# Two more weight blocks multiplied by seven products: a re-planned order for ten paired blocks instead of eight

## The chip, the cores and the metric

The kernel runs on all 8 cores of one Trainium2 chip. Each core works on its own 4 of the 32 samples with the same program and the cores exchange nothing. The metric is the time on the device of the slowest core, in microseconds (us).

## The reference

The input x is (32, 128, 2048). A grouped one-dimensional convolution (4 groups, 9 taps, padding 4) is applied to it, and a term of the conditioning vector and a bias are added. The result h, read as (sample, row, 2048), goes through a feed-forward layer whose weight W is 2048 x 2048, with a low-rank part (LoRA) of four experts weighted by a softmax:

```
h   = conv(x, weight) + (cond @ c_weight.T)[:, :, None] + bias
y   = h @ W_base.T + b_base
z   = einsum('bth,erh->bter', h, lora_A[active])
al  = softmax(log(prior + EPS) + h @ router_W.T + router_b)[active]
out = x + y + sum over e of al_e * (z_e @ lora_B[active].T) * SCALING
```

Almost all arithmetic is `h @ W_base.T`: for each core 512 rows of h (4 samples of 128) by 2048 by 2048.

## The kernel before

**Split numbers.** Each float32 operand is written as a float16 "high" part and a float16 "low" part (the rest). A product is three float16 matmuls: high by high, low of the weights by high of h, and high of the weights by low of h. ScalarE (ACT) makes each high part by a scaled copy (`high_w`, `high_p`, `high_t2`), VectorE (DVE) each low part by one subtraction (`low_w`, `low_p`, `low_t2`). The scale of a block comes from a bound: ACT sums absolute values per row (`sum_w`), DVE folds them (`spread_w`), TensorE (PE) sums over partitions by a tiny matmul (`bound("w..")`), and DVE reads that sum back (`take`, in `scale_w`).

**Blocks.** W has `NOB` = 16 blocks of 128 output rows, 1 MB each, which arrive in a ring of 4 float32 slots (`raw`) by `load_w`, issued by SyncE's queue (SP). The split halves live in a ring of `WS` = 12 slots (`W16`). The first `NB` = 8 blocks are **plain**. Blocks 0 to 4 are computed in units of 256 columns, `LOW` and `HIGH` (units 0 to 4 and 5 to 9); blocks 5, 6 and 7 in units of 512 columns (10, 11, 12). A unit on PE is `unit_part(u, 0)`, `(u, 1)` and `(u, 2)`, 16 matmuls each. DVE's `leave(u)` adds its result into the output tile `xres` and frees the accumulator (`y_free`).

**Pairs.** The other blocks go two by two (pair j is blocks NB+2j and NB+2j+1) with seven half-size products instead of eight, Strassen's scheme in Winograd's form, in the order `A11, S1, S2, S4, S3, A12, A22`. A product is 24 matmuls of 256 columns. A pair needs four sums of weight halves (`add_halves`) on DVE; seven splits, where two plain blocks need four; four copies out of the accumulator on ACT (`copy_out`); three `join`s on DVE; and two `leave_pair`s in place of two `leave`s. Once for all pairs, four combinations of h are made in place (`make_t(T1..T4)`) and split (`high_t2`, `low_t2`).

**LoRA.** Beside units 7 and 8 PE computes the products `z_products` into the bank Z, DVE does `logits` and `softmax`, PE sums a bound (`bound("z")`) and turns the result (`turn`), ACT copies it (`copy_zT`), and then one matmul per block (`lora(b)`) follows. ACT moves each result to a ring of three buffers (`leave_lora`), GpSimd's queue adds it to the output in memory (`store_lora`). `lora(b)` waits for `leave_lora(b - 3)`.

**Order.** Every engine runs a written-out list, strictly in order, with semaphore waits. Pair j's `bound` for pair j+1 stands on PE directly behind `product(j, A11)`; the DVE step that it waits for (`spread_w`) stands behind all seven `low_p` of pair j; this step waits for ACT's two `sum_w`. The Z bank may be written by the z products only after the last bound in that bank has been read by DVE:

```
def z_products():
    pe.wait_ge(taken, T_AT[[k for k in SUMMED if B_BANK[k] == "Z"][-1]])
```

Bounds alternate between the banks E and Z up to `BEFORE_Z`. In the kernel before as in the changed one the last in Z is that of block 6, `w6`.

Of the kernel before, what the change touches and what calls it, by code (L numbers as in the profile page):

```python
# [31 lines left out]
NOB = O // P  # L32
# [19 lines left out]
NB = 8  # L52
# [25 lines left out]
def adaln_ffn(nc, xc, xr, tconv, ctx_w, cw, wt, ar, loraB, b_base, active, out):  # L78
    with ExitStack() as ctx:
# [257 lines left out]
        def of(ts):  # L337
# [3 lines left out]
        READY = ["c", "q", "x1", "x2", "x0", "s1", "s2", "w0", "w1", "s3", "w2", "w3", "w4", "w5", "ab", "w6", "w7", "w8", "z"]  # L341
        SUMMED = ["c", "q", "x1", "x2", "x0", "s1", "s2", "w0", "w1", "s3", "w2", "w3", "w4", "ab", "w5", "w6", "w7", "w8", "z"]
        TAKEN = ["c", "q", "x1", "x2", "x0", "s1", "s2", "w0", "w1", "s3", "w2", "w3", "w4", "ab", "w5", "w6", "w7", "w8", "z"]
        SUMS = ["x1", "x2", "ctx", "s1a", "s1b", "s2a", "s2b", "w0", "w1", "s3b", "w2", "s3a", "w3", "w4", "w5", "b", "w6", "w7",
                "w8", "w9"]
        SUMS += [f"w{b}" for b in range(NB + 2, NOB)]

        BEFORE_Z = 17
# [3 lines left out]
        READY, SUMMED, TAKEN = READY + PAIRS[1:], SUMMED + PAIRS[1:], TAKEN + PAIRS[1:]  # L352
# [15 lines left out]
        def _(sp):  # L368
# [69 lines left out]
            load_w(14)  # L438
            load_w(15)
            for b in range(NB, NOB - 1):  # L440
                store(b)
# [9 lines left out]
        def _(pool):  # L451
# [50 lines left out]
            for b in range(3):  # L502
                store_lora(b)
            for b in range(3, NB):
                store_lora(b)
# [7 lines left out]
        def _(act):  # L513
# [187 lines left out]
            high_w(6, 0)  # L701
            add_bias(6)
            high_w(6, 1)
            high_t2(T1)
            high_w(7, 0)
            sum_w(9)
            high_w(7, 1)
            add_bias(7)
            exp_logits()
            high_p(0, A11)  # L710
            copy_zT()
            high_t2(T2)
            high_p(0, S1)
            for b in range(3):
                leave_lora(b)
            high_p(0, S2)
            sum_w(10)
            high_t2(T3)
            high_p(0, S4)
            high_p(0, S3)  # L720
            sum_w(11)
            for b in range(3, 6):
                leave_lora(b)
            high_p(0, A12)
            high_p(0, A22)
            high_t2(T4)
            add_bias(8)
            add_bias(9)
            for b in range(6, NB):
                leave_lora(b)  # L730
            for j in range(NPAIR):

                n = j + 1
                if j:
                    copy_out(j - 1, A22)
# [13 lines left out]
                if j:  # L749
                    for b in pair_of(j - 1):  # L750
                        leave_lora(b)
# [8 lines left out]
        def _(dve):  # L760
# [421 lines left out]
            scale_w(6)  # L1182
            low_a()
            low_w(5, 0)
            scale_w(7)
# [3 lines left out]
            low_w(6, 0)  # L1189
            leave(6)  # L1190
            make_t(T1)
            make_t(T3)
            low_w(6, 1)
            leave(7)
            make_t(T2)
            spread_w(8)
            low_w(7, 0)
# [3 lines left out]
            scale_w(8)  # L1201
            leave(9)
            low_w(7, 1)
            scale_z()
            low_t2(T1)
            low_p(0, A11)
            add_halves(0, S1)
            add_halves(0, S2)
            low_p(0, S1)
            leave(10)  # L1210
            low_t2(T2)
            low_p(0, S2)
            make_t(T4)
# [3 lines left out]
            leave(11)  # L1217
            low_t2(T3)
            low_p(0, S3)
            spread_w(10)  # L1220
            low_p(0, A12)
            low_p(0, A22)
            low_t2(T4)
            leave(12)
            for j in range(NPAIR):

                n = j + 1
                if j:
                    leave_pair(pair_of(j - 1)[1])
# [356 lines left out]
```

## Time and profile before

| what | value |
|---|---|
| time, three runs | 217.81 us (217.18 to 217.94) |
| the profiled execution | 217.67 us, span 215.8 us |
| spans of the eight cores | 214.2 to 215.8 us, granted clock 0.996 to 1.000 |
| PE busy | 204.3 us, 95% of the span |
| DVE busy | 181.6 us, 84% |
| ACT busy | 151.9 us, 70% |
| GpSimd busy | 27.4 us, 13% |
| PE busy from 60 to 200 us | all of it |

The span runs from the first to the last instruction of the slowest core (core 2). Around it lie 1.87 us of the profiled execution's own time. The granted clock is a share of TensorE's full 2.4 GHz. In a row of instructions, "out<-in" gives the tiles, then come the shapes; what stands in square brackets is idle time ahead of the instruction and who ended it. Recorded durations of neighbours on one engine overlap a little, so the start-to-start distance in a busy stretch ("spacing") is somewhat less than the duration.

### The profile page before, as it was taken

The numbers are of one execution on the slowest core, as the hardware profiler recorded it, in microseconds if no ns is written. First come the engines' busy times: TensorE is split into PE (matmuls) and PEld (weight loads), VectorE is DVE, ScalarE is ACT, GpSimd is POOL, SyncE is SP. The second block draws the span as 40 slices with busy tenths as digits, with TensorE's granted clock in tenths as the row PEclk, the third lists the DMA queues.
The fourth block names the chain that finished last, engine by engine and source line by source line (L and its number), as shares of the span: only waits on it lengthen the run. The fifth ranks groups of instructions, "written<-read, shape, count | busy, mean of one in ns | idle before, by whom it ended". The sixth has DMA issues, their size and how long they took to land.

```text
span 215.8 us, 4721 instructions; the slowest of 8 cores (214.2 to 215.8 us)
## 1 busy us (share of the span) xinstructions
PE 204.3 (95%) x1846; PEld 167.6 (78%) x1846; DVE 181.6 (84%) x383; ACT 151.9 (70%) x219; POOL 27.4 (13%) x39
## 2 busy tenths in 40 slices
PE   0897999999999999999999999999999999999993
PEld 0786899989899889998544444788888888888882
DVE  6469998999899979998799988899989989990154
ACT  2468889998999997380267699899569968911400
POOL 4000005881000000000004004101000300200300
PEclk9999999999999999999999999999999999999999
DMA  6999996259955500625546965995683540181162
GB/s 108 284 323 330 358 297 213 59 197 242 299 194 193 197 3 0 234 61 219 172 117 191 264 151 103 228 277 139 116 290 129 66 131 3 6 139 55 6 94 97
DMA packets 11493, 35.53 MB, mean 165 GB/s; under 512 B 1584, under 2 KB 2096, under 8 KB 9328
## 3 DMA queue, kind: packets, MB, share of 16 engines
q1 hardware_dynamic: 9216, 30.47, 44.9%
q0 software_dynamic: 2256, 4.76, 13.4%
q8 instruction: 15, 0.25, 0.4%
q14 instruction: 6, 0.05, 0.1%
HBM read 27.36 MB, written 7.86 MB: 163 GB/s over the span
## 4 chain that ended last, share of the span: by engine, by line
PE 81%; DVE 8%; issue 4%; DMA 3%; ACT 2%; SPq 1%; DVEq 0%; ACTq 0%
PE Y L1382 12%; PE Y L1363 12%; PE Y L1367 12%; PE C L1285 7%; PE Y L1446 6%; PE Y L1445 6%; PE Y L1444 6%; PE C L1444 3%; PE C L1445 3%; PE C L1446 3%; DMA T<-tconv 3%; PE C L1301 3%; DVE W L855 2%; PE C L1393 2%; PE Z L1446 2%
## 5 line engine op out<-in xcount | busy, mean ns | idle before, releaser
L1363 PE MATMUL Y<-h,W 128*128 128x256 f16 (+1 forms) x208 | 55.3, 296 | 0.4 <-DVE W L855 0.4
L1367 PE MATMUL Y<-h,W 128*128 128x256 f16 (+1 forms) x208 | 55.3, 297 | 0.0
L522 ACT ACTIVATE junk<-raw 128x2048 bf16<-128x2048 f32 x16 | 30.5, 1908 | 1.3 <-DMA raw<-wt 1.1
L496 POOL DMA_DIRECT2D out<-T x14 | 12.1, 867 | 143.3 <-ACT T L598 132.0
L1285 PE MATMUL C<-T,xh 128*128 128x256 f16 (+1 forms) x336 | 29.3, 246 | 0.8 <-DVE xh L819 0.3
L1382 PE MATMUL Y<-h,W 128*128 128x256 f16 (+1 forms) x208 | 29.9, 297 | 0.0
L1285 PEld LDWEIGHTS C<-T,xh 128*128 128x128 f16 x336 | 26.3, 98 | 3.4 <-DVE xh L819 0.8
L1444 PE MATMUL Y<-xf,W 128*128 128x256 f16 x96 | 26.2, 273 | 0.0
L1446 PE MATMUL Y<-xf,W 128*128 128x256 f16 x96 | 26.2, 273 | 0.0
L1445 PE MATMUL Y<-xf,W 128*128 128x256 f16 x96 | 26.2, 272 | 0.0
L1363 PEld LDWEIGHTS Y<-h,W 128*128 128x128 f16 x208 | 20.3, 97 | 7.5 <-DVE W L855 0.6
L1382 PEld LDWEIGHTS Y<-h,W 128*128 128x128 f16 x208 | 20.0, 98 | 7.4
L1367 PEld LDWEIGHTS Y<-h,W 128*128 128x128 f16 x208 | 20.3, 97 | 6.7
L855 DVE SCALAR_TENSOR_TENSOR W<-raw,ws,W 128x1024 f16<-128x1024 f32 x16 | 20.4, 1280 | 1.2 <-ACT W L567 1.1
L861 DVE SCALAR_TENSOR_TENSOR W<-raw,ws,W 128x1024 f16<-128x1024 f32 x16 | 20.3, 1276 | 0.7 <-ACT W L575 0.7
L575 ACT ACTIVATE W<-raw,ws 128x1024 f16<-128x1024 f32 x16 | 17.7, 1152 | 3.2 <-DVE ws L774 3.1
L567 ACT ACTIVATE W<-raw,ws 128x1024 f16<-128x1024 f32 x16 | 18.2, 1137 | 0.1
L598 ACT ACTIVATE T<-C,linv 128x128 f32<-128x128 f32 x56 | 15.2, 386 | 1.6 <-PE C L1393 1.3
L590 ACT COPY cx<-Y 128x256 f32<-128x256 f32 x11 | 4.1, 369 | 14.8 <-PE Y L1446 14.5
L522 ACT ACTIVATE junk<-xf 128x1032 bf16<-128x1032 f32 (+1 forms) x8 | 8.0, 1001 | 5.5 <-DMA xf<-xc 5.4
L606 ACT ACTIVATE xres<-xres,biasT 128x512 f32<-128x512 f32 x16 | 11.0, 732 | 0.0
L1336 PE MATMUL Z<-A,h 128*128 128x72 f16 x64 | 10.7, 193 | 0.0
(191 smaller groups left out, 453.5 us busy)
## 6 DMA issues: line engine op xcount, KB each, us to landing
raw<-wt SPq DMA_DIRECT2D x16, 1024.0 KB, 8.0
xres<-xr SPq DMA_DIRECT2D x16, 256.0 KB, 5.4
out<-xres SPq DMA_DIRECT2D x15, 256.0 KB, 3.4
xf<-xc SPq DMA_DIRECT2D x7, 516.0 KB, 11.1
out<-T POOLq DMA_DIRECT2D x14, 256.0 KB, 5.9
T<-tconv SPq DMA_DIRECT2D x2, 384.0 KB, 7.4
xf<-xc SPq DMA_DIRECT2D x2, 258.0 KB, 6.4
out<-xres SPq DMA_DIRECT2D x2, 128.0 KB, 1.8
```

Source lines behind the costliest of these rows:

```text
L522: nc.scalar.activation(junk[:, 0:n], x, ACT.Abs, scale=times, accum_out=col).then_inc(x_sum, 1)
L567: nc.scalar.activation(w16(2 * b + half, 0), raw_half(b, half), ACT.Copy, scale=ws[:, b:b + 1]).then_inc(w_hi, 1)
L575: nc.scalar.activation(w16(half_no(j, k), 0), pair_half(j, k), ACT.Copy, scale=ws[:, b:b + 1]).then_inc(w_hi, 1)
L855: nc.vector.scalar_tensor_tensor(out=w16(no, 1), in0=raw_half(b, half), scalar=ws[:, b:b + 1], in1=w16(no, 0), op0=ALU.mult, op1=ALU.subtr ...
L861: nc.vector.scalar_tensor_tensor(out=w16(no, 1), in0=pair_half(j, k), scalar=ws[:, b:b + 1], in1=w16(no, 0), op0=ALU.mult, op1=ALU.subtrac ...
L1285: mm = nc.tensor.matmul(o[:, lo:hi_, :], x[:, gi, j:j + 2 * P - 1:2], T16[:, wp, g, s * P:s * P + (hi_ - lo) * CG], start=first and gi == ...
L1363: nc.tensor.matmul(o, w0, hh, start=kb == 0, stop=False)
L1367: nc.tensor.matmul(o, w1, hh, start=False, stop=False)
L1382: my = nc.tensor.matmul(o, w16(2 * b + kb // HKB, 0)[:, kb % HKB * P:(kb % HKB + 1) * P], hl, start=False, stop=kb == KB - 1)
L1444: nc.tensor.matmul(o, w0, high, start=first and r == 0, stop=False, skip_group_check=not first)
L1445: nc.tensor.matmul(o, w1, high, start=False, stop=False, skip_group_check=not first)
L1446: mp = nc.tensor.matmul(o, w0, low, start=False, stop=r == R - 1, skip_group_check=not first)
```

## The change

`NB` becomes 6: blocks 6 and 7 are paired too, so there are five pairs and eleven units. All sums of halves stay on DVE. The lists of all engines are written anew from about unit 5 on. The core of it:

```
-NB = 8
+NB = 6
-        BEFORE_Z = 17
+        BEFORE_Z = 16
@@ SP
             load_res(7)
-            load_w(10)
             for b in range(5):
                 store(b)
                 load_res(b + NX)
+            load_w(10)
             load_w(11)
-            for b in range(5, 7):
+            for b in (5, 6):
                 store(b)
                 load_res(b + NX)
             load_w(12)
-            load_w(13)
             store(7)
             load_res(7 + NX)
+            load_w(13)
+            store(8)
+            store(9)
             load_w(14)
             load_w(15)
@@ ACT, behind add_bias(5)
+            high_t2(T1)
+            high_p(0, A11)
+            high_p(0, S1)
+            exp_logits()
+            add_bias(6)
+            add_bias(7)
+            high_t2(T2)
+            high_p(0, S2)
+            sum_w(9)
+            copy_zT()
+            high_p(0, S4)
+            high_p(0, S3)
+            high_p(0, A12)
+            copy_out(0, A11)
+            high_t2(T3)
+            copy_out(0, S1)
+            high_p(0, A22)
+            copy_out(0, S2)
+            high_t2(T4)
+            high_p(1, A11)
+            high_p(1, S1)
+            for b in range(3):
+                leave_lora(b)
+            for k in (S2, S4, S3, A12, A22):
+                high_p(1, k)
+            for b in range(3, NB):
+                leave_lora(b)
+            for b in pair_of(1):
+                add_bias(b)
+            for b in pair_of(2):
+                sum_w(b)
+            for j in range(1, NPAIR):
@@ DVE, behind stage(7)
+            low_h(8)
+            low_h(7)
             spread_w(6)
-            low_h(8)
-            spread_w(7)
-            low_h(7)
             scale_ab()
             scale_w(5)
             leave(4)
             bias_logits()
-            scale_w(6)
             low_a()
             low_w(5, 0)
-            scale_w(7)
             leave(5)
             low_b()
             low_w(5, 1)
-            low_w(6, 0)
+            make_t(T1)
+            scale_w(6)
             leave(6)
...
+            add_halves(0, S1)
+            low_p(0, A11)
             make_t(T3)
+            make_t(T2)
             leave(7)
+            low_p(0, S1)
             logits()
             softmax()
             leave(8)
+            low_t2(T1)
             leave(9)
             scale_z()
             add_halves(0, S2)
+            low_p(0, S2)
             low_t2(T2)
             add_halves(0, S4)
             add_halves(0, S3)
             low_p(0, S4)
+            make_t(T4)
+            spread_w(8)
+            low_p(0, S3)
+            scale_w(8)
             low_t2(T3)
             low_p(0, A12)
+            leave(10)
             low_p(0, A22)
             low_t2(T4)
+            join(0, S4)
+            join(0, S3)
+            add_halves(1, S1)
+            add_halves(1, S2)
+            low_p(1, A11)
+            low_p(1, S1)
+            join(0, A12)
+            leave_pair(pair_of(0)[0])
+            add_halves(1, S4)
+            add_halves(1, S3)
+            for k in (S2, S4, S3, A12, A22):
+                low_p(1, k)
+            spread_w(10)
+            for j in range(1, NPAIR):
@@ PE, behind unit 4
-            unit_part(5, 0)
+            unit(5)
+            unit_part(6, 0)
             bound("w6")
-            unit_part(5, 1)
-            bound("w7")
-            unit_part(5, 2)
-            unit(6)
+            unit_part(6, 1)
+            unit_part(6, 2)
             z = z_products()
             unit(7, z)
             unit(8, z)
-            unit_part(9, 0)
-            bound("w8")
-            unit_part(9, 1)
-            unit_part(9, 2)
+            unit(9)
             unit_part(10, 0, beside={4: lambda: bound("z")})
             unit_part(10, 1, beside={12: turn})
             unit_part(10, 2)
             first_loras()
-            unit(11)
-            for l in range(3, 6):
-                lora(l)
-            unit(12)
-            for l in range(6, NB):
-                lora(l)
             for j in range(NPAIR):
                 for k in range(NPROD):
                     product(j, k)
                     if k == A11 and j < NPAIR - 1:
                         bound(PAIRS[j + 1])
+                    if j == 0 and k == A12:
+                        for l in range(3, NB):
+                            lora(l)
```

The bodies of the loops over j from 1 on are what they were.

## Rows read from the trace of the kernel before

**Rows 1.** The waits of PE over the span: total us, times, longest us.
```profile
PE E_ L1268 <- DVE bm L1008: 3.8, 1, 3.8
PE Y L1363 <- DVE W L855: 0.4, 1, 0.4
```

**Rows 2.** The chain that ended last, on PE: start us, us.
```profile
115.03 0.22 PE Y L1363
...
125.39 0.65 PE C L1393 x3
...
157.88 0.24 PE C L1393
...
176.71 0.24 PE C L1393
```

**Rows 3.** The timeline of PE: start us, us, instruction.
```profile
84.27 0.20 PE L1336 MATMUL Z<-A,h 128*128 128x72 f16 x1
...
96.57 1.91 PE L1382 MATMUL Y<-h,W 128*128 128x256 f16 x16
...
103.61 0.38 PE L1363 MATMUL Y<-h,W 128*128 128x512 f16 x1
...
157.69 0.17 PE L1265 MATMUL E_<-bm,ones 128*128 128x1 bf16 x1
```

**Rows 4.** The timeline of DVE, 81 to 108 us.
```profile
81.94 2.34 DVE L1080 SCALAR_TENSOR_TENSOR B<-wide,abs_,B 32x2048 f16<-32x2048 f32 x1
...
87.50 2.28 DVE L884 TENSOR_TENSOR xf<-xf 128x2048 f32<-128x2048 f32 x1
...
105.97 0.16 DVE L770 TENSOR_SCALAR zq<-E_ 128x4 int32<-128x4 int32 x1 [0.26 <-PE E_ L1268]
...
107.72 2.28 DVE L899 TENSOR_TENSOR xh<-xf,xh 128x2048 f16<-128x2048 f32 x1
```

**Rows 5.** The timeline of DVE in pair 0, 139 to 156 us.
```profile
139.54 0.16 DVE L770 TENSOR_SCALAR wi<-E_ 128x1 int32<-128x1 int32 x1 [0.58 <-PE E_ L1266]
...
140.11 1.22 DVE L869 TENSOR_TENSOR wide<-raw 128x1024 f32<-128x1024 f32 x1
...
144.90 1.27 DVE L861 SCALAR_TENSOR_TENSOR W<-raw,ws,W 128x1024 f16<-128x1024 f32 x1
...
149.69 0.41 DVE L907 TENSOR_TENSOR cx<-C,cx 128x256 f32<-128x256 f32 x1
...
153.08 0.21 DVE L912 TENSOR_SCALAR yinv<-hu,wu 128x4 f32<-128x4 f32 x1
...
154.38 1.28 DVE L861 SCALAR_TENSOR_TENSOR W<-raw,ws,W 128x1024 f16<-128x1024 f32 x1
155.58 0.24 DVE L780 STREAM_TRANSPOSE btT<-bt 128x64 f32<-128x64 f32 x1
```

**Rows 6.** The timeline of ACT, 89 to 154 us.
```profile
89.81 1.90 ACT L582 CAST xh<-xf 128x2048 f16<-128x2048 f32 x1 [4.67 <-DVE xf L884]
...
102.72 1.15 ACT L575 ACTIVATE W<-raw,ws 128x1024 f16<-128x1024 f32 x1 [3.07 <-DVE ws L774]
...
128.28 3.18 ACT L598 ACTIVATE T<-C,linv 128x128 f32<-128x128 f32 x12
...
135.15 1.41 ACT L606 ACTIVATE xres<-xres,biasT 128x512 f32<-128x512 f32 x2
...
151.68 1.91 ACT L522 ACTIVATE junk<-raw 128x2048 bf16<-128x2048 f32 x1
```

**Rows 7.** The timeline of PE on core 0: its last matmul.
```profile
210.99 0.27 PE L1446 MATMUL Y<-xf,W 128*128 128x256 f16 x1
```

**Rows 8.** Stretches of core 0: width, busy us of PE, PEld, DVE, ACT, GpSimd, then granted clock, DMA share, GB/s.
```profile
213.50:214.00 0.50, 0.00 (x0) 0.00 (x0) 0.00 (x0) 0.00 (x0) 0.00 (x0) 0.58 0.32 107
214.00:214.50 0.50, 0.00 (x0) 0.00 (x0) 0.00 (x0) 0.00 (x0) 0.00 (x0) 0.50 0.00 0
```

**Rows 9.** DMA issues of weight blocks: KB each, median us from issue to landing.
```profile
raw<-wt SPq DMA_DIRECT2D x16, 1024.0 KB, 8.0
```

More of the change, by code:

```diff
@@ L434, in _ @@
             load_w(12)
-            load_w(13)
             store(7)
             load_res(7 + NX)
+            load_w(13)
+            store(8)
+            store(9)
             load_w(14)
             load_w(15)
-            for b in range(NB, NOB - 1):
+            for b in range(10, NOB - 1):
                 store(b)
@@ L501, in _ @@
             gather_b()
-            for b in range(3):
-                store_lora(b)
-            for b in range(3, NB):
+            for b in range(NB):
                 store_lora(b)
@@ L700, in _ @@
             add_bias(5)
-            high_w(6, 0)
+            high_t2(T1)
+            high_p(0, A11)
+            high_p(0, S1)
+            exp_logits()
             add_bias(6)
-            high_w(6, 1)
-            high_t2(T1)
-            high_w(7, 0)
+            add_bias(7)
+            high_t2(T2)
+            high_p(0, S2)
             sum_w(9)
[L707 to L710, printed above, removed]
             copy_zT()
-            high_t2(T2)
-            high_p(0, S1)
+            high_p(0, S4)
[9 more added lines that the diff above has]
+            high_p(1, S1)
             for b in range(3):
                 leave_lora(b)
[L716 to L722, printed above, removed]
-                leave_lora(b)
[L724 to L731, printed above, removed]
+            for k in (S2, S4, S3, A12, A22):
+                high_p(1, k)
+            for b in range(3, NB):
+                leave_lora(b)
+            for b in pair_of(1):
[3 more added lines that the diff above has]
+            for j in range(1, NPAIR):
                 n = j + 1
-                if j:
-                    copy_out(j - 1, A22)
+                copy_out(j - 1, A22)
                 copy_out(j, A11)
@@ L748, in _ @@
                     high_p(n, A22)
-                if j:
-                    for b in pair_of(j - 1):
-                        leave_lora(b)
+                for b in pair_of(j - 1):
+                    leave_lora(b)
                 if n < NPAIR:
@@ L1216, in _ @@
             low_p(0, S4)
-            leave(11)
+            make_t(T4)
+            spread_w(8)
+            low_p(0, S3)
+            scale_w(8)
             low_t2(T3)
-            low_p(0, S3)
-            spread_w(10)
             low_p(0, A12)
+            leave(10)
             low_p(0, A22)
             low_t2(T4)
-            leave(12)
-            for j in range(NPAIR):
+            join(0, S4)
[12 more added lines that the diff above has]
+            for j in range(1, NPAIR):
                 n = j + 1
-                if j:
-                    leave_pair(pair_of(j - 1)[1])
+                leave_pair(pair_of(j - 1)[1])
                 if n < NPAIR:
```

27 lines of the change are left out of this document (6 added, 21 removed).

## The prediction

> **What bounds the kernel now.** I read the clocks of the cores first: all near full, so matmul time is not distorted. Then PE's waits: over the whole span only a wait of 3.8 us at the start and crumbs are left, the last of them 0.4 us in unit 0 [rows 1]. From 60 to 200 us PE has no gap, and the chain that ended last is PE nearly throughout. So a matmul saved is time saved, as long as PE's order keeps being fed. Then DVE's and ACT's timelines, to see how far ahead of PE they are. DVE is not far ahead. In pair 0 its last low part starts at 154.38 and the fold of the next bound at 155.58 [rows 5], and PE uses that bound at 157.69 [rows 3]: about 1.7 us of slack after the fold has ended.
>
> **What PE saves.** A plain block costs 125.39 - 115.03 = 10.36 us. A pair costs 176.71 - 157.88 = 18.83 us with two lora matmuls, which are 0.65 / 3 = 0.22 us each, so 18.4 us without, 2.63 us per product [rows 2]. Two blocks by a pair instead: 20.7 - 18.4 = 2.3 us less. The number of lora matmuls stays 16, and the bound matmuls about balance at 0.1 us.
>
> **What DVE and ACT get.** DVE: three more low parts, four sums, three joins, less one scale. Spacings from pair 0 [rows 5]: a scale 140.11 - 139.54 = 0.57, a sum (144.90 - 140.11) / 4 = 1.2, a low part (149.69 - 144.90) / 4 = 1.2, a join 0.35 (recorded 0.41), a leave_pair 154.38 - 153.08 = 1.3, a fold 0.45. That is 3.6 + 4.8 + 1.0 - 1.0 = about 8.4 us more. ACT: three more high parts of 1.15 and four copies of 0.4, about 5 us more [rows 6]. Both must be done before a PE that wants to be 2.3 us earlier. Since every list is in order, I walk the four lists from the point of departure, always with these spacings and the later of "engine free" and "what it waits for".
>
> *Step 1, the z products.* Unit 7 needs `w6` taken by DVE. Before, that came at 76 us, in an idle spot. After, `scale_w(6)` stands behind low_b, low_w(5, 1) and make_t(T1). low_b starts at 81.94 before, with scale_w(7) (0.6) just ahead of it, so at 81.3 after; it lasts 2.4, the low part 1.2, make_t(T1) 2.3 [rows 4], so the take ends at 87.25. PE wants its first z product at 84.25 [rows 3]. **Stall 3.0 us**, and with it wait the rest of units 7 to 10, z_done, and so logits on DVE.
>
> *Step 2, to pair 0.* PE's rows up to unit 10 move by 3.0: unit 8's last part starts at 99.6, unit 10 at 106.6 [rows 3], ends at 117.3, three loras to 118.0, product A11 to 120.6. DVE's read of z's bound moves from 105.97 to 108.9 and its batch of small steps ends 1.75 later, at 110.7 [rows 4]. Behind it on DVE: sum S2 to 111.9; ACT's high part of it (1.15) to 113.1; its low part to 114.3; low_t2(T2) 2.2 to 116.5; sums S4 and S3 to 118.8; low S4 120.1 (ACT ready at 118.9); make_t(T4) 122.3; the fold of block 8 to 122.8. PE's `bound("w8")`, behind A11, waits for it. **Stall 2.3 us**, PE goes on at 122.95.
>
> *Step 3, the loras.* S1, S2, S4, S3 end at 133.4. DVE meanwhile does low S3, scale, low_t2(T3), low A12, leave(10), low A22, low_t2(T4) and join S4: 10.4 us, so 133.1, just in time. Join S3 to 134.0, sum S1 of pair 1 to 135.2, ACT's high part to 136.4, and only then ACT's leave_lora(0..2), 3.18 us for the twelve copies [rows 6], to 139.5. PE, which has ended A12 at 136.0, stands at lora(5) until then. **Stall 2.9 us**: A22 runs to 142.3, A11 of pair 1 to 144.9.
>
> *Step 4, the bound of block 10.* PE now needs the fold for w10. DVE from 134.0: two sums, two lows, join, leave_pair(6), sum S4, to 141.6, sum S3 to 142.8, five lows to 148.8. The fold also needs ACT's sum_w(11). ACT: high S4 cannot start before 141.7, then S3 (waits for its sum, 142.85), A12, A22 to 146.1; leave_lora(3..5) to 149.05; two add_bias (1.3) to 150.35; two sum_w of 1.9 plus 0.2 for the read-out to 154.45 [rows 6]. Fold to 154.95. PE passes the bound at 155.05. **Stall 10.1 us**. DVE stands idle before the fold for 5.7 of it.
>
> *Step 5, the rest.* From this bound on the order is that of before. Before, the bound behind A11 of pair 1 was passed at 157.69 with two further pairs to come [rows 3]; now three are to come. So the end moves by 155.05 - 157.69 + 18.83 = +16.2 us. DVE and ACT enter about 0.9 us later against PE than before, which the 1.7 us of slack covers; a pair costs DVE 18.0 us, PE 18.8, so no new stall.
>
> **The clock.** A PE that stands for 10 us may get a lower clock. On core 0 the last matmul ends at 211.26 [rows 7]; the granted clock is 0.58 on average in the stretch from 213.5 and 0.50, the 1.2 GHz level, in the next [rows 8], so it fell 2.3 us after the last matmul or a little later. No row shows how soon it returns. Bounds: nothing, or twice as long at half clock as the fall took to come on both sides, up to 3.6 us lost. At half clock for about as long as the fall took (2.3 to 3.8 us) it loses 1.2 to 1.9; I take 1.8, all of it behind the long stall, since the three shorter stalls (2.3 to 3.0) are near the point of the fall. The Trainium skill (TensorE: Matmul & The Clock Gate, section "Part 1: The HAM clock gate") says that an idle array falls to 1.2 GHz and gets 2.4 GHz back only some time after it works again; by that rule the long stall surely costs something, as the row of the fall suggests, and a sum without the term would be 1.8 us lower.
>
> **DMA.** load_w(10) now stands behind store(0..4) and load_res(8..12) on SP, but it waits for the low part of A12 (128.0) anyway; landing takes 8.0 [rows 9], 136, and sum_w(10) comes at 150.35: hidden by 14 us. load_w(13) stands behind store(7) and load_res(15): leave_pair(7) ends at 156.2, the store and the load's issue take about 4, landing 8, so 168 against a sum_w(13) at 170.6. If that cover of 2.5 us goes, PE waits at the next bound for what is beyond. GpSimd's queue gets two fewer early store_loras, and nobody waits long for it.
>
> **The sum.** 217.67 + 16.2 + 1.8 = 235.7 us against the profiled execution, +8.3%. The median of the runs, 217.81, is 0.14 higher; I leave the 235.7. Without any stall it would be 215.4.
>
> **Rivals.** (a) *The feed keeps up*: PE without a gap, 217.7 - 2.3 = 215.4. It needs the bound of block 10 passed by 157.69 - 18.83 = 138.9; that is the point from which it is faster rather than slower. Against it: DVE's work alone, from 83.7 (end of low_b) to that fold with not a moment of waiting, is eight sums and fifteen low parts (8 + 15) x 1.2 = 28 us, eight passes over h of 2.2 to 2.3 (18), five leaves, leave_pair and joins (7), z's small steps, scales and folds (7), so about 60 us, which gives 144. (b) *DVE alone sets it*: if ACT's sums are in time in some way I misjudge, the fold comes between 144 and 149.3, the end at +5.2 to +10.5, so 223 to 228, to 230 with the clock. (c) *The clock costs more*: each of the shorter stalls also drops it, and the chain from z through DVE stretches: 2 to 5 us more, 238 to 241. (d) *load_w(13) late*, +1 to +3 us, joins (c). (e) *A wait misread*: step 1 or step 3 isn't there; each takes 3 us off, 230 to 233.
>
> **How the numbers follow.** Forecast (233.5 to 238) 0.60; (c), (d) 0.14; (e) 0.10; (b) 0.10; (a) 0.04; between (a) and (b) 0.02. The range 229 to 240 holds the forecast, (e), and most of (c). A difference under 0.5% (1.1 us) could not be told from none: faster 0.04, same 0.01, slower 0.95.
>
> **What the profile would show.** PE gaps: at 84 us for 3.0, seen at the matmuls into Z and released by DVE's take; at about 120.6 at a bound for 2.3, released by DVE's fold; at about 136.6 at the loras, released by ACT's leave_lora, 2.9 in all; at about 145 for 10.1, released by a DVE fold that itself waited for ACT `junk`. Then 18.8 us per pair with no gap, and a granted clock under 1.00 somewhere in 145 to 160. I am wrong if the gap at 84 us is missing (a take is earlier than I think), if sum_w(11) ends well before 154, or if pairs 2 to 4 have gaps.

## The result, and the profile after

The changed kernel takes **251.5 us** (median of 10 runs, 250.25 to 252.59) against 217.83 us before (10 runs beside it): 1.1565 times as long, interval 1.152 to 1.161. The forecast was 235.7 with a range to 240. The direction held, the size did not. The profiled execution took 249.64 us, span 247.8 us.

The first view is the table of the cores of the changed kernel: span and mean granted clock.

```profile
core 0: 233.3 us, clock 0.963
core 1: 236.6 us, clock 0.957
core 2: 246.9 us, clock 0.905
core 3: 247.8 us, clock 0.911
core 4: 235.4 us, clock 0.964
core 5: 238.0 us, clock 0.957
core 6: 233.7 us, clock 0.971
core 7: 237.2 us, clock 0.957
```

The same picture, with two to six low cores (mean clock 0.89 to 0.91), is in all 14 executions on record from this chip.

Two numbers are to be explained, not one. Six cores run 233.3 to 238.0 us, near the forecast's span of 233.8 (235.7 less the 1.87 around the span). Cores 2 and 3 run 9 to 14.5 us longer at a lower clock, and they set the time.

The waits of PE on core 3, total us, times, longest us, answer to [rows 1]:

```profile
PE E_ L1266 <- DVE bm L779: 12.2, 2, 9.8
PE E_ L1269 <- DVE bm L1006: 3.8, 1, 3.8
PE C L1394 <- ACT T L597: 2.6, 3, 1.3
...
PE Z L1337 <- DVE wi L768: 2.2, 1, 2.2
```

The wait of 3.8 us at the start was there before. The other three groups shown are new, and they are the four stalls of the forecast's walk (the two of 2.4 and 9.8 us are in one row). PE's timeline of core 6 shows where they stand (start us, us, in brackets the idle time ahead); its first row answers to the first of [rows 3], its last to the last of [rows 3]:

```profile
85.50 0.21 PE L1337 MATMUL Z<-A,h 128*128 128x72 f16 x1 [2.22 <-DVE wi L768]
...
121.24 0.19 PE L1266 MATMUL E_<-bm,ones 128*128 128x1 bf16 x1 [2.40 <-DVE bm L779]
...
137.45 0.39 PE L1394 MATMUL C<-zT,B 96*128 96x512 f16 x1 [1.29 <-ACT T L597]
...
139.51 0.39 PE L1394 MATMUL C<-zT,B 96*128 96x512 f16 x1 [0.64 <-ACT T L597]
...
154.94 0.18 PE L1266 MATMUL E_<-bm,ones 128*128 128x1 bf16 x1 [9.79 <-DVE bm L779]
```

(A third wait of the loras, 0.64 us, lies between at 138.48.) DVE's timeline of core 6 shows what PE waited for. It answers to [rows 4, 5]:

```profile
83.09 2.29 DVE L882 TENSOR_TENSOR xf<-xf 128x2048 f32<-128x2048 f32 x1
85.29 0.15 DVE L768 TENSOR_SCALAR wi<-Z 128x1 int32<-128x1 int32 x1
...
154.38 0.24 DVE L778 STREAM_TRANSPOSE btT<-bt 128x64 f32<-128x64 f32 x1 [5.66 <-ACT junk L521]
```

The take of `w6` stands right behind make_t(T1), and the fold of w10 waited 5.66 us for ACT's `junk`, that is for `sum_w(11)`. ACT's timeline of core 6, against [rows 6]:

```profile
136.27 3.19 ACT L597 ACTIVATE T<-C,linv 128x128 f32<-128x128 f32 x12
...
152.34 1.91 ACT L521 ACTIVATE junk<-raw 128x2048 bf16<-128x2048 f32 x1
154.16 0.19 ACT L521 ACTIVATION_READ_ACCUMULATOR junk<-raw 128x1 f32 x1
```

Between PE's second and third stall DVE stands once more, before `low_t2(T4)`. It waits for ACT's `high_t2(T4)`, which stands behind the copy of product S2, which waits for PE. DVE's row, then ACT's two, core 6:

```profile
130.53 2.29 DVE L897 TENSOR_TENSOR xf<-xf 128x2048 f16<-128x2048 f32 x1 [1.70 <-ACT xf L581]
...
128.33 0.37 ACT L589 COPY cx<-Y 128x256 f32<-128x256 f32 x1 [1.20 <-PE Y L1447]
128.60 1.90 ACT L581 CAST xf<-xf 128x2048 f16<-128x2048 f32 x1
```

Now the clock. Three levels of it appear below: 1.00 (2.4 GHz), 0.50 (1.2 GHz, "half clock"), and a third, 0.81. Stretches of core 3 behind the long stall: width, busy us and instructions (x) of PE, PEld, DVE, ACT, GpSimd, then granted clock, DMA share, GB/s.

```profile
156.00:160.00 4.00, 3.93 (x20) 2.66 (x21) 3.83 (x11) 2.05 (x3) 0.00 (x0) 0.51 1.01 238
160.00:164.00 4.00, 4.00 (x38) 3.46 (x37) 3.97 (x5) 2.87 (x5) 0.00 (x0) 1.00 0.60 165
164.00:168.00 4.00, 4.00 (x37) 3.50 (x35) 4.00 (x5) 4.00 (x7) 0.00 (x0) 0.94 0.62 253
168.00:200.00 32.00, 32.00 (x246) 26.30 (x244) 24.80 (x46) 23.07 (x38) 3.40 (x4) 0.81 0.55 124
200.00:232.00 32.00, 32.00 (x242) 25.96 (x241) 17.48 (x28) 13.96 (x27) 1.70 (x2) 0.81 0.20 43
```

The same stretches of core 6:

```profile
156.00:160.00 4.00, 4.00 (x26) 2.98 (x24) 3.83 (x7) 2.48 (x3) 0.00 (x0) 0.67 0.42 121
160.00:164.00 4.00, 4.00 (x40) 3.58 (x38) 4.00 (x5) 3.62 (x6) 0.00 (x0) 1.00 0.81 301
168.00:200.00 32.00, 32.00 (x294) 28.25 (x293) 29.11 (x53) 26.61 (x39) 2.89 (x4) 1.00 0.53 132
```

Both cores get the full clock back some 4 us after the stall. Core 6 keeps it. Core 3, and its neighbour core 2, fall to 0.81 at about 167 us and stay there to the end: 246 matmuls in 32 us against 294. PE is busy all the time on both, so no view of waits shows this loss.

From the bound to the end, core 6 takes 233.7 - 154.94 = 78.8 us and core 3 takes 247.8 - 156.07 = 91.7 us. The same program is 13.0 us longer behind the same stall.

**The sum taken apart by core.** On the six cores that kept the full clock, the bound of block 10 is passed between 154.14 (core 0) and 158.75 (core 5), where the forecast had 155.05. The rest takes 79.2 us on core 0 and 79.25 on core 5 (238.0 - 158.75). The forecast without its clock term has 215.8 - 157.69 + 18.83 = 76.9 [rows 3]. So the clock behind the long stall costs 1.9 to 2.3 us, close to the forecast's 1.8.

Ahead of the bound the short stalls cost clock too, on some cores. (Part of the spread is older: the cores pass the bound of block 6, ahead of all four stalls, at 78.6 to 81.0.) From the end of the first stall to the bound of block 8 five cores take 35.7 us (core 6: 121.24 - 85.50) and cores 1, 5 and 7 take 37.3, 1.5 us more; the forecast had 35.7. From there to the bound of block 10 all eight take 33.7 to 34.0 us where the forecast had 155.05 - 122.95 = 32.1. These are the 1.7 us that DVE waits before `low_t2(T4)`, because PE comes out of the second stall at half clock and ends product S2 late; e5 below has cores that show this. That core 6 passes the bound at 154.94, within 0.1 us of the forecast, is therefore luck: it left the first stall 1.75 us earlier than forecast (85.50 against 87.25) and lost 1.7 behind the second. The drops show in core 1's stretches (same columns).

```profile
86.00:92.00 6.00, 5.93 (x80) 5.05 (x81) 5.33 (x9) 3.97 (x3) 0.00 (x0) 0.72 0.83 262
120.00:130.00 10.00, 7.61 (x56) 5.96 (x55) 9.83 (x16) 5.10 (x6) 0.00 (x0) 0.83 0.01 2
138.00:146.00 8.00, 5.42 (x29) 3.39 (x27) 7.96 (x12) 6.80 (x16) 2.71 (x3) 0.79 0.76 138
```

The low clock at 0.81 did not come in every execution of every kernel below, so each result says in how many it came: those in which some core's mean clock is about 0.93 or less with a span to match. Where it sets in behind a stall late in the kernel, the mean is 0.89 to 0.93. A mean of 0.81 to 0.84 over the whole span says that the level was there nearly from the start, so that such an execution says nothing of a late stall. The kernel before has it too, rarely: in 2 of the 61 executions timed beside all these runs (246.95 us with cores 6 and 7 at 0.855; 254.34 with cores 2 and 3 at 0.82), without a cause that the record shows. So a long stall is not the only way to it.

### The profile page after: what moved, and what is told of

The parts are those of the page before. It is cut to its first block, busy times and chain, and to the rows that moved or that the text cites. A ratio compares the mean times of both kernels' runs of the same rounds, so it can differ in the third digit from the quotient of the medians.

```text
span 247.8 us, 4885 instructions; the slowest of 8 cores (233.3 to 247.8 us)
## 1 busy us (share of the span) xinstructions
PE 219.2 (88%) x1918; PEld 182.1 (73%) x1918; DVE 190.6 (77%) x388; ACT 156.6 (63%) x226; POOL 29.0 (12%) x39
## 4 chain that ended last, share of the span: by engine, by line
PE 56%; DVE 18%; ACT 11%; issue 10%; DMA 3%; SPq 0%; DVEq 0%; ACTq 0%
PE Y L1447 7%; PE Y L1446 7%; PE Y L1445 7%; DVE W L853 4%; PE C L1445 4%; PE C L1447 4%; PE C L1446 4%; PE Y L1364 3%; PE Y L1368 3%; ACT junk L521 3%; PE Y L1383 3%; PE C L1286 3%; DMA T<-tconv 3%; ACT W L574 2%; ACT T L597 2%
## 5 line engine op out<-in xcount | busy, mean ns | idle before, releaser
L1364 PE MATMUL Y<-h,W 128*128 128x256 f16 (+1 forms) x176 | 43.2, 281 | 0.4 <-DVE W L853 0.4
L1368 PE MATMUL Y<-h,W 128*128 128x256 f16 (+1 forms) x176 | 43.2, 282 | 0.0
L1447 PE MATMUL Y<-xf,W 128*128 128x256 f16 x120 | 35.6, 296 | 0.0
L1445 PE MATMUL Y<-xf,W 128*128 128x256 f16 x120 | 35.5, 296 | 0.0
L1446 PE MATMUL Y<-xf,W 128*128 128x256 f16 x120 | 35.5, 296 | 0.0
L574 ACT ACTIVATE W<-raw,ws 128x1024 f16<-128x1024 f32 x20 | 22.0, 1143 | 1.7 <-DVE ws L772 1.6
L1383 PE MATMUL Y<-h,W 128*128 128x256 f16 (+1 forms) x176 | 22.7, 282 | 0.0
L589 ACT COPY cx<-Y 128x256 f32<-128x256 f32 x14 | 5.1, 369 | 23.8 <-PE Y L1447 23.8
L1364 PEld LDWEIGHTS Y<-h,W 128*128 128x128 f16 x176 | 17.2, 98 | 3.6 <-DVE W L853 0.6
L1383 PEld LDWEIGHTS Y<-h,W 128*128 128x128 f16 x176 | 17.0, 98 | 3.7
L1368 PEld LDWEIGHTS Y<-h,W 128*128 128x128 f16 x176 | 17.2, 98 | 2.9
L574 ACT ACTIVATE W<-wide,ws 128x1024 f16<-128x1024 f32 x10 | 11.6, 1156 | 8.1 <-issue 3.7
L1446 PEld LDWEIGHTS Y<-xf,W 128*128 128x128 f16 x120 | 12.7, 106 | 3.0 <-issue 0.6
L1447 PEld LDWEIGHTS Y<-xf,W 128*128 128x128 f16 x120 | 12.7, 106 | 2.3
L1445 PEld LDWEIGHTS Y<-xf,W 128*128 128x128 f16 x120 | 12.7, 106 | 2.3
```

The costliest lines, as they stand in the source:

```text
L574: nc.scalar.activation(w16(half_no(j, k), 0), pair_half(j, k), ACT.Copy, scale=ws[:, b:b + 1]).then_inc(w_hi, 1)
L1364: nc.tensor.matmul(o, w0, hh, start=kb == 0, stop=False)
L1368: nc.tensor.matmul(o, w1, hh, start=False, stop=False)
L1383: my = nc.tensor.matmul(o, w16(2 * b + kb // HKB, 0)[:, kb % HKB * P:(kb % HKB + 1) * P], hl, start=False, stop=kb == KB - 1)
L1445: nc.tensor.matmul(o, w0, high, start=first and r == 0, stop=False, skip_group_check=not first)
L1446: nc.tensor.matmul(o, w1, high, start=False, stop=False, skip_group_check=not first)
```

## The experiments

Every ratio is against runs of the kernel before on the same chip.

**The same kernel again (e5, e11, e12).** No edit; three other chips.

> The changed kernel unaltered, beside the other three on one chip, to see on how many cores and how often the granted clock stays near 0.81 behind the long stall. If it belongs to the kernel: about 251 again, with some pair of cores at a mean clock of 0.90 in every execution. If it belongs to the chip that it was first run on: about 236, as the undisturbed cores of the first profile.

Measured on chip 4: median 238.99 us (237.98 to 254.5, 6 executions); ratio, from the undisturbed ones alone, 1.0956, interval 1.0928 to 1.0984. Four of the six had no core under clock 0.956: 237.98 to 239.65, middle 238.3. This is the time of the changed kernel without the 0.81 level.

Its profiled execution is one of these and shows what half clock behind the second stall costs. Core 0, where the clock did not fall there, and below it core 1, where it did:

```profile
124.00:128.00 4.00, 4.00 (x39) 3.59 (x37) 3.93 (x5) 1.45 (x3) 0.00 (x0) 1.00 0.02 6
```

```profile
124.00:128.00 4.00, 4.00 (x24) 2.94 (x22) 3.92 (x5) 1.14 (x3) 0.00 (x0) 0.57 0.02 6
```

From the bound of block 8 to that of block 10 core 0 takes 154.71 - 122.56 = 32.15 us (core 3, also without a fall, 32.14; forecast 32.1), core 1 takes 156.72 - 122.78 = 33.94. DVE's wait before `low_t2(T4)` is 0.15 us on core 0 and 1.82 on core 1.

> The changed kernel unaltered once more, for how often the low clock stays: 251 if on most executions as in the first timing, 239 if on few as in the second.

Measured on chip 3: 251.56 us (250.46 to 252.24), all 6 executions with low cores.

> The changed kernel unaltered, as the measure of how readily the low clock stays on this chip: 251 where it does in most executions, 239 where in few.

Measured on chip 10: 252.19 us, all 6 with nearly all cores low. So the kernel has two levels, 238 and 251 to 252. Which one comes more often differs from chip to chip. The first result, 251.5, is of the upper one.

**Take the long stall away (e3).** ACT's two sums come earlier, and from pair 1 on the bound stands behind S2 on PE instead of A11:

```diff
 ACT
+            for b in pair_of(2):
+                sum_w(b)
             for b in range(3, NB):
                 leave_lora(b)
             for b in pair_of(1):
                 add_bias(b)
-            for b in pair_of(2):
-                sum_w(b)
...
 PE
-                    if k == A11 and j < NPAIR - 1:
+                    if k == (S2 if j else A11) and j < NPAIR - 1:
```

(`copy_out(j, S1)` is also moved ahead of the next pair's first high part.)

> The changed kernel without its long stall, all three short ones left: ACT's sums of blocks 10 and 11 ahead of the three loras and the two biases, PE's bound for the next pair behind product S2 instead of A11 from pair 1 on, and ACT's copy of S1 ahead of the next pair's first high parts, without which that order would not end. By the walk: fold of block 10 at 149.3 instead of 154.95, PE passes the bound at 150.1 without a stall, A11 of pair 1 ends at 144.9 as before, and the end moves by 144.9 - 157.69 + 18.83 = +6.0 us against the kernel before, plus 1 to 2 us of clock behind the short stalls: 225. That is if the low clock that stays comes from the long stall. If it comes from the five pairs or the short stalls, some cores keep 0.81 and it is 236 to 240.

Measured: 250.06 us, ratio 1.1464 (1.1433 to 1.1495). The waits of PE, core 0:

```profile
PE Y L1445 <- issue: 9.9, 3, 3.3
PE C L1394 <- ACT T L597: 6.9, 4, 4.3
...
PE E_ L1266 <- DVE bm L779: 2.4, 1, 2.4
```

The long stall at the bound is gone and others stand in its place, so the forecast of 225 missed. The bound comes two products later, so DVE's sums and ACT's high parts for the next pair come later too. On ACT the copy of product S2 stands behind these high parts, and PE may start S3 only when it is done: 3.3 us, three times (the profile names no releaser; on core 0 PE goes on at 191.60, ACT's copy ends at 191.50). And `lora(6)` needs `leave_lora(3)`, which the moved sums now hold up. In the profiled execution all eight cores lie between 245.0 and 248.2 at clock 0.943 to 0.957: its time is waits. One of the 4 executions was 266.34, with cores 0 and 1 low nearly from the start (0.835 and 0.837).

**The same with the short stalls moved away too (e4).** To e3 are added:

```diff
 ACT
+            sum_w(9)
             exp_logits()
...
             for b in range(3):
                 leave_lora(b)
+            high_p(1, A11)
+            high_p(1, S1)
 DVE
+            scale_w(6)
             low_b()
...
             spread_w(8)
+            make_t(T4)
```

and each is taken out where it stood.

> The one before with the three short stalls moved away as well: scale_w(6) ahead of low_b, sum_w(9) ahead of exp_logits and the fold of block 8 ahead of make_t(T4), leave_lora(0..2) ahead of the first high parts of pair 1. What is left is DVE's own 60 us of work, which lets PE pass the bound of block 10 at about 145 where it would like 142: 218 to 221, granted clock 0.99 or more on all cores. If it is above 225, a stall that I have not seen is left. It would be 215.4 if DVE kept up.

Measured: 244.48 us, ratio 1.1235 (1.1206 to 1.1263). PE's timeline of core 6:

```profile
147.90 0.61 PE L1394 MATMUL C<-zT,B 96*128 96x512 f16 x1 [10.64 <-ACT T L597]
```

Steps 1, 2 and the first part of 3 are gone, yet a 10.64 us wait stands in place of the long one, at lora(6), with another releaser. `lora(6)` is the next instruction behind the bound, and its releaser `leave_lora(3)` comes late on ACT by itself; the moved sums, 4.0 us ahead of it, make it later (in e6, where they stand behind it, it starts at 142.65 on core 0, while PE is ready at 137.2). So part of this wait had stood behind the bound all along, and part was made by the edit. Both e3 and e4 are failed tests of the clock; they teach to look for the next wait behind the one that is removed, and for what the move itself holds up.

**Only the short stalls moved away (e6, e13).** The four moves of e4 alone, in the changed kernel; the order of the bounds and of ACT's two sums is that of the change. DVE's part:

```diff
+            scale_w(6)
             low_b()
             low_w(5, 1)
             make_t(T1)
-            scale_w(6)
...
-            make_t(T4)
             spread_w(8)
+            make_t(T4)
```

> The changed kernel with its three short stalls moved away (scale_w(6) ahead of low_b; sum_w(9) ahead of exp_logits and the fold of block 8 ahead of make_t(T4); leave_lora(0..2) ahead of pair 1's first high parts), the long one left. By the walk ACT ends sum_w(11) at 151.0, PE passes the bound of block 10 at 151.6 after a stall of 14.9: 217.7 + (151.6 - 157.7 + 18.8) + 2 = 232.4. So three stalls of 7.5 us together give back only 3.5. If the low clock that stays comes from the long stall alone, the slowest core is 12 us higher, 244, as often as in the unaltered one; if the short stalls are needed for it, 232.

Measured: 233.5 us (232.81 to 233.72, 5 executions), ratio 1.0716 (1.0701 to 1.0732), all cores at clock 0.963 or more; the walk had given 232.4. On the slowest core of the profiled execution the bound is passed at 151.62, where the walk had 151.6. The wait before the bound, which the short ones had shortened, is now whole:

```profile
PE E_ L1266 <- DVE bm L779: 14.6, 2, 14.5
```

> The changed kernel with its three short stalls moved away and the long one left, once more, beside the unaltered one. It gave 233.5. If the long stall alone is enough for the clock that stays at 0.81: 244 to 247 wherever the unaltered one gives 251. If the short stalls take part in it: 233 to 234 here too.

Measured on chip 10: 233.71 us (233.55 to 245.62), low clock in 2 of 6. On the chip where the changed kernel itself had it in 6 of 6, a stall of 14.5 us mostly did not bring it.

**DVE's and ACT's work in another order (e7, e14).** e6, and ACT's sums of blocks 10 and 11 directly behind the high part of (1, S2):

```diff
-            for k in (S2, S4, S3, A12, A22):
+            high_p(1, S2)
+            for b in pair_of(2):
+                sum_w(b)
+            for k in (S4, S3, A12, A22):
                 high_p(1, k)
```

> The same with ACT's sums of blocks 10 and 11 ahead of the high parts of S4 to A22 of pair 1. This is rival (b), DVE alone sets the fold: it comes at 145.7, PE passes at 145.8 after a stall of 9.0: 217.7 + (145.8 - 157.7 + 18.8) + 2 = 226.6. With a low clock that stays: 238. If it doesn't fall 5 us or more below the one before, ACT's chain was not what held the fold.

Measured: 228.16 us, ratio 1.0462 (1.0447 to 1.0478); the walk had given 226.6. One of its 6 executions was 257.87, with cores 4 and 5 low nearly from the start (0.81). PE waits 8.7 us before the bound on six cores, which pass it at 143.7 to 145.9 (walk 145.8). Cores 5 and 6 pass it at 147.2 to 147.4, since ACT's `sum_w(11)` waited 2.4 and 2.8 us there for its weight block to land; these two cores set the time. This is the best of the versions with five pairs, and it lies in the range of rival (b), whose condition, ACT's sums in time, it meets.

> The same with ACT's sums of blocks 10 and 11 earlier, so that the long stall is 9 us instead of 15, once more. It gave 228.2. With the clock that stays: 238 to 241; without: 228.

Measured on chip 10: 241.34 us (240.73 to 242.04), ratio 1.1071; all eight cores low in all 6 executions. A stretch of core 2 behind the stall:

```profile
165.00:230.00 65.00, 65.00 (x493) 52.96 (x492) 40.97 (x76) 32.82 (x60) 5.14 (x6) 0.81 0.37 84
```

and the same stretch of core 5 in e13, on the same chip:

```profile
165.00:230.00 65.00, 61.72 (x561) 54.20 (x558) 47.34 (x97) 36.87 (x64) 6.05 (x8) 1.00 0.45 98
```

The kernel with the shorter stall (8.7 to 9.4 us before the bound, by core, against 14.5) has the lower clock and is 7.6 us slower.

**A stall put into the kernel before (e1, e15, e17; e2, e16; e18).** None of the change is in these. GpSimd clears an unused tile n + 1 times behind product A11 of pair 1, and PE waits for that before the bound; n = 14, 6 or 22 gives 9.3, 4.2 or 14.5 us.

```diff
+            pool.wait_ge(p_done, NPROD + 1)
+            for i in range(14):
+                link(nc.gpsimd.memset(ARsel[:, :, :], 0.0))
+            nc.gpsimd.memset(ARsel[:, 0, :], 0.0).then_inc(held, 1)
...
+                    if j == 1 and k == A11:
+                        pe.wait_ge(held, 1)
```

> The kernel before, with one long wait put in and nothing else: behind product A11 of pair 1 PE waits for GpSimd, which starts then and clears a dead tile 15 times, for an estimated 9 to 10 us. Theory (the long stall itself brings the low clock that stays): on some pair of cores the granted clock settles near 0.81 for the rest of the span, as on cores 2 and 3 of the changed kernel, and the slowest core ends at 217.8 + 9.5 (the stall) + 2 (the time at half clock) + about 10 (some 45 us at 0.81), so 237 to 241. Rival (the low clock belongs to the five pairs or to the crowd of waits of the changed kernel): 217.8 + 9.5 + 2 = 229, and the clock goes back to 1.00 on all cores.

Measured on chip 14: 229.67 us, ratio 1.0547 (1.0503 to 1.0591). Three of the 4 executions are undisturbed, 228.85 to 230.42; the middle one, 228.93, is 11.3 us more than before for 9.3 us of stall, so 2.0 of clock. The fourth was 261.31: cores 2 and 3 at 0.93, as behind a late stall, and cores 0 and 1 at 0.83, nearly from the start.

> The same with 7 clears, for an estimated 4 to 5 us of wait. If any stall long enough to drop the clock to half can be followed by the low clock: 231 to 236. If only a stall near 10 us is: 217.8 + 4.5 + 1.5 = about 224.

Measured: 224.41 us, ratio 1.0314 (1.0292 to 1.0335), none of 4 low. 6.8 us more for 4.2, so 2.6 of clock: no less than the stall twice as long.

> The kernel before with the one inserted stall of 9.3 us, once more. It gave 229.7 and one execution of 261. If the stall alone, without the changed kernel's five pairs, brings the clock that stays: 238 to 245 in most executions here; if not, 229.

Measured on chip 10: 238.85 us (238.66 to 239.04), low clock in all 6. Core 0:

```profile
170.00:180.00 10.00, 10.00 (x81) 8.31 (x80) 9.15 (x9) 8.04 (x16) 0.39 (x1) 0.86 0.00 0
180.00:225.00 45.00, 45.00 (x341) 36.64 (x339) 25.01 (x48) 21.31 (x41) 4.76 (x6) 0.81 0.29 52
```

That is the behaviour of the changed kernel, made in the old one by one wait. The kernel before, timed 11 times beside it, had no core under 0.996.

> The kernel before with one inserted stall of 4.2 us behind A11 of pair 1. It gave 224.4 on a chip where the 9.3 us stall gave 229.7 and one execution in four at 261. If any drop to half clock can be followed by the clock that stays: 231 to 236 on a chip where the 9.3 us stall gives 239. If it takes the long one: 224.

Measured on chip 13: 224.7 us (223.98 to 261.22). In the one execution of 261.22, cores 4 to 7 have a mean clock of 0.814 to 0.841, so the level was there long before this stall; in none of the 6 did it set in behind it. The others give 2.5 us of clock for 4.2 of stall.

> The 9.3 us stall once more, as the measure of this chip: 229 to 230 where the clock does not stay low, 239 where it does.

Measured on chip 13: 238.0 us (229.41 to 239.19), 4 of 6 low, each with mean clocks near 0.93 on the low cores; the kernel before, 11 times beside it, none under 0.996. Its profiled execution was one of the others, core 0:

```profile
180.00:225.00 45.00, 43.97 (x399) 38.51 (x396) 29.94 (x68) 21.89 (x44) 5.14 (x6) 1.00 0.36 66
```

> The same with an inserted stall of about 14.5 us. The changed kernel with a stall of 14.5 us kept a full clock in most executions where the one with 8.7 us kept it in none. If the length decides that, this one gives 217.9 + 14.5 + 2 to 3 = 235, below the 239 of the shorter stall. If a longer stall is only worse: 244 or more.

Measured on chip 13: 234.66 us (234.46 to 235.74), ratio 1.0767 (1.0753 to 1.0781), none of 6 low. PE's waits, core 5:

```profile
PE E_ L1270 <- POOL ARsel L510: 14.5, 1, 14.5
```

So on this chip PE standing 5.2 us longer gives an end 3.3 us earlier, because the 0.81 level stays away. GpSimd's clears are more here than in e17, so it is not they that bring the level.

**Short stalls in the kernel before (e10, e8).** e10: about 2 us ahead of unit 7 alone, by seven clears on GpSimd. e8: this, one of 1.1 us ahead of unit 12 (`nap` at 2), and the 9.3 us one.

```diff
+            pool.wait_ge(y_done, 7)
+            for i in range(6):
+                link(nc.gpsimd.memset(iot[:, :], 0))
+            nc.gpsimd.memset(iot[:, :], 0).then_inc(nap, 1)
...
+            pe.wait_ge(nap, 1)
             unit(7, z)
```

> The kernel before with the first of the inserted short stalls alone, about 2 us ahead of unit 7. If one stall this short is enough for the low clock that stays on a pair of cores (as the onset at 88 us on cores 6 and 7 in the run with three stalls suggests): 250 to 255 in most executions. If the long one behind it is needed: 217.7 + 2 + 1 to 1.5 at half clock = 221.

Measured: 219.87 us, ratio 1.0093 (1.007 to 1.0116), no low clock in 6. The wait is 1.9 us and so is the loss of 2.05: one short stall costs its length.

> The kernel before with four pairs and three inserted stalls: about 2.5 us ahead of unit 7, about 2.5 us ahead of unit 12, and the 9.3 us behind A11 of pair 1, all by GpSimd clearing dead tiles. The long one alone gave 229.7. If the row of stalls brings the low clock that stays: slowest core 243 to 250 in most executions. If not: 229.7 + 5 + 1 to 3 (half clock behind the short ones) = 237.

Measured on chip 4: 256.28 us (232.58 to 269.94, 8 executions), a pair of neighbouring cores low in 7 of 8. Core 6, and below it core 4 of the same execution:

```profile
94.00:140.00 46.00, 44.89 (x270) 24.58 (x269) 35.20 (x63) 22.98 (x42) 6.71 (x13) 0.81 0.55 139
```

```profile
94.00:140.00 46.00, 44.75 (x307) 25.44 (x304) 39.80 (x69) 27.58 (x47) 6.69 (x13) 1.00 0.68 166
```

Here the level set in at about 90 us (0.84 from 90 to 92, 0.81 from 92 on), 5 us behind the first short stall, which ended at 85.36, and long before the 9.3 us one. The kernel before had it in 1 of 11 executions on this chip. The same short stall alone, on another chip, did not bring it. So no length of stall is a safe bound, and short stalls are not excluded as a trigger.

**make_t moved to GpSimd (e9).** Five pairs, the four in-place combinations of h on GpSimd, lists re-ordered for it; meant to be the version that beats both.

```diff
+            q = [h_quarter(k) for k in range(4)]
+            nc.gpsimd.tensor_tensor(q[0], q[0], q[2], ALU.subtract).then_inc(t_made, 1)
...
-            make_t(T1)
-            scale_w(6)
```

> Five pairs with the 9.1 us of make_t taken off DVE: GpSimd, idle from 55 to 115 us, makes the four combinations (the second with its sign turned, which ACT and DVE undo in the split), and ACT's and DVE's lists up to pair 1 are ordered so that DVE has pair 0's sums and low parts behind it when the logits come. The walk with the same spacings gives the fold of block 10 at about 135 to 136, ahead of the 138.9 from which five pairs win, and PE without a gap: 215.4. If GpSimd's passes take longer than 8 us each, or slow DVE down, PE stalls at pair 0: 218 to 224. If DVE's work was not what held the changed kernel, this stays at 226 or more.

Measured: 246.81 us (237.63 to 248.09, 7 executions, low cores in 6 of them), against 251.56 for the changed kernel on the same chip; it missed. GpSimd's timeline, core 7, then DVE's:

```profile
77.11 4.51 POOL L508 TENSOR_TENSOR xf<-xf 128x2048 f32<-128x2048 f32 x1
81.71 4.52 POOL L510 TENSOR_TENSOR xf<-xf 128x2048 f32<-128x2048 f32 x1
```

```profile
77.74 3.92 DVE L964 TENSOR_SCALAR yinv<-hu,wu 128x2 f32<-128x2 f32 x1
...
82.22 4.03 DVE L1103 TENSOR_TENSOR bias<-pri,ARsel 128x4 f32<-128x4 f32 x1
```

A DVE instruction on 2 or 4 elements per partition lasts until GpSimd's pass ends (77.11 + 4.51 = 81.62, and 77.74 + 3.92 = 81.66; 81.71 + 4.52 = 86.23, and 82.22 + 4.03 = 86.25). On core 7 four DVE instructions on 2 to 128 elements per partition were held so, one per pass, 3.7 to 4.4 us each beyond their own time, which is more than the 9.1 us that the passes were to save DVE. PE waited 4.6 us twice for `leave`, and half of the cores fell to a mean clock of 0.924 in the profiled execution besides. The Trainium skill (SBUF — State Buffer, section "SBUF: two separate sides") says that VectorE and GpSimd share a pair of ports as an exclusive lock, held for the whole instruction; the two ends above agree.

## Why the prediction was wrong

**What bounds the kernel, and what PE saves: right.** No matmul time was in question, and each stall below is one in which PE waited for DVE or ACT.

**Step 1 (forecast 3.0 us, PE goes on at 87.25): right in place and releaser, 2.2 to 2.9 in size.** The take stood behind make_t(T1) as read; core 6 had it at 85.29. PE went on at 84.60 to 87.67, on seven of the eight cores earlier than forecast.

**Step 2 (2.3 us, PE goes on at 122.95): right.** 2.4 us; PE went on at 121.24 on core 6 and 122.29 on core 3.

**Step 3 (2.9 us at the loras): the stall right, its place in time not.** 1.29 + 0.64 + 0.64 = 2.6 us, released by ACT's copies, in three portions. But the walk let DVE do `low_t2(T4)` without a wait. Where PE left the second stall at half clock, DVE waited 1.7 to 1.8 us for ACT there, and all that follows came later by that.

**Step 4 (10.1 us, bound passed at 155.05, DVE idle 5.7): right in chain and size, its time on core 6 by luck.** 9.8 us on cores 3 and 6, 6.9 to 8.4 on the others, where PE arrived later; DVE idle 5.66. The bound was passed at 154.14 to 158.75, 154.94 on core 6. e6 and e7, whose forecasts come from the same walk (232.4 and 226.6, measured 233.5 and 228.2), confirm the chain.

**Step 5 (no new stall): right.** PE has no wait behind the bound on core 3 or core 6; on core 6 the rest took 78.8 us against 76.9 without a clock term.

**DMA: hidden, right.** No wait of PE behind the bound was released by a transfer.

**The clock: this step failed.** The prediction put 1.8 us, "all of it behind the long stall". Two things were wrong in it.

The smaller one: the short stalls cost clock as well, which the prediction held for unlikely and kept as rival (c). Half clock behind the first stall cost 1.5 us on the cores that had it, half clock behind the second 1.7 on nearly all, through DVE's wait before `low_t2(T4)`; behind the third the bound came at most 0.3 later. Added to the 1.9 to 2.3 behind the long stall this is about 5 us on a core that has all of them, where the sum had 1.8. Step 1, up to 1.5 us early on such cores (core 4 of e5: 85.77 against 87.25), took part of it back. The changed kernel without the 0.81 level took 238.3 (e5) against the forecast 235.7. This size was inside rival (c)'s 238 to 241, and its mechanism, a chain from z through DVE that stretches, is what happened.

The larger one: behind the long stall the clock doesn't only return late; it returns and falls again, to 0.81, and stays there for the 80 us that are left. The bounds that the prediction took, "nothing, or twice as long at half clock", came from one fall to 0.50 at the end of the kernel [rows 8], and had no case for a third level. The level costs core 3 13.0 us against core 6, and 251.5 - 238.3 = 13.2 us from chip to chip. This is the term that put the time outside the range of 229 to 240. None of the three signs of being wrong that the prediction named came up, since none of them was a sign of the clock. The runs with one wait put into the old kernel show that the stall is enough by itself: 9.3 us of it brought the level in 6 of 6 executions (e15) and 4 of 6 (e17), where the kernel before, in 11 executions on each of these chips, ran all eight cores at 0.996 to 1.000. Neither the fifth pair, nor DVE's load, nor the moved DMAs are needed.

The Trainium skill (TensorE: Matmul & The Clock Gate, section "Part 1: The HAM clock gate") describes a limiter that takes a die to 13/16 of the clock while three or more of its cores run dense matmuls. The value of the level agrees with the 0.81 seen. The rest is at odds with these traces: the kernel before has all eight cores dense at 0.996 to 1.000 (all but 2 of the executions whose clocks are on record), and in the changed kernel cores 2 and 3 fell while 0 and 1 of the same die stayed at 1.00 behind 164 us. Here the measurement decides: dense matmuls on all cores alone brought the level rarely, behind a stall it came often, and it may take two neighbouring cores alone.

**Left open.** What decides whether the level sets in. Longer is not worse: on one chip 14.5 us brought it in 0 of 6 executions (e18) and 9.3 us in 4 of 6 (e17); on another 14.5 us in 2 of 6 (e13), and 9.3 us (e15) and the stall of about 9 us in e14 in 6 of 6. One chip seems to differ from another (the changed kernel: 2 of 6, 6 of 6, 6 of 6). What brought it in 2 executions of the kernel before is not known; no trace of them was kept. In e8 it came ahead of the long stall. How the eight cores' stalls lie against each other in time could matter; that was argued, not tried.

No version with five pairs beat the kernel before; the best, e7, is at 1.0462.

## What to carry to other kernels

A walk of written-out lists, with spacings from the trace, gave the lengths of four stalls within 0.8 us each (core 3). Check its times as well as its stalls: two errors of 1.7 us cancelled here on one core. And look for the second wait that stands behind the one you remove. Where a change makes a steadily busy PE stand for some us on all cores, the stall's own length isn't its price: add 2.0 to 2.6 us for the half clock, add 1.5 to 1.7 for a stall of 2.2 to 2.9 us where the clock falls behind it, and hold a lasting lower level (here 13 us of 80, with PE "busy" throughout) as a case of its own, with a chance of its own. Read the granted clock core by core and stretch by stretch before explaining a time by waits, and repeat on another chip before trusting a median.

## What the hardware showed that was not expected

- A granted clock of 0.81 that sets in 5 us (e8) to 11 us (the changed kernel) behind a PE stall and lasts nearly to the end of PE's work, but for half clock behind a further stall (e8), on pairs of neighbouring cores (2 and 3 here, 6 and 7 in e8) or on all eight (e14, e15): 246 matmuls in 32 us instead of 294.
- A PE stall of 9.3 us can end later than one of 14.5 us: 238.0 against 234.66 on the same chip.
- Where the level stays away, a stall of 4.2 us costs 2.5 to 2.6 us beyond its length (e16, e2), one of 9.3 us 2.0 to 2.2 (e1, e17), one of 14.5 us 2.2 (e18), one of 1.9 us 0.2 (e10).
- DVE instructions on 2 and 4 elements per partition last 3.9 and 4.0 us while GpSimd's two-input pass of 2048 float32 (4.5 us) runs.
